# Copy order on ScalarE, key copies on GpSimd and TensorE sums in the last tile of a fused attention and mixture-of-experts layer

### Which function is being tuned?

```python
def layer(x, W_dq, W_uq, W_dkv, W_uk, W_uv, W_o, We, be, Wg, bg):   # x: (4, 512, 128) f32, 16 heads of 8
    h = layernorm(x)
    Q = heads((h @ W_dq) @ W_uq)
    K, V = heads((h @ W_dkv) @ W_uk), heads((h @ W_dkv) @ W_uv)
    x = x + merge(softmax(causal(Q @ K.T / sqrt(8))) @ V) @ W_o
    h = layernorm(x)
    gates, idx = top_k(softmax(h @ Wg + bg), 2)        # 8 experts, gates normalised to 1
    return x + sum(gates[k] * (h @ We[idx[k]] + be[idx[k]]) for k in (0, 1))
```

### What does the change do?

Five edits. ScalarE's copy of PV stands ahead of the exponential of the same step. GpSimd issues the 12 key transfers of rows 2 and 3 as well. Three stages move by one step: the query projection of row 2 earlier, its key projection and the transposes of row 3 later. Attention scores stay out of the bank SA2 for three steps more after the experts of rows 0 to 2. In the tail TensorE adds the eight weighted products of tile 1 and its residual, and four of the products of tile 3, which ScalarE weights; VectorE adds only twelve experts and that half sum; GpSimd sums only tile 0, once the last gates are done.

```diff
@@ -40,7 +40,6 @@
 NSM = 3
 NPR = 3
-NK = 2
 WARM = (10, 2, 2, 1)
@@ -48,8 +47,8 @@
-PREP = {2: dict(ln1=33, ln1_var=35, ln1_out=37, ln1_out2=38, xT=44, q=48, k=50, stack=53, v=92),
-        3: dict(ln1=57, ln1_var=59, ln1_out=61, ln1_out2=62, xT=64, q=68, k=72, stack=75, v=140)}
+PREP = {2: dict(ln1=33, ln1_var=35, ln1_out=37, ln1_out2=38, xT=44, q=47, k=51, stack=53, v=92),
+        3: dict(ln1=57, ln1_var=59, ln1_out=61, ln1_out2=62, xT=65, q=68, k=72, stack=75, v=140)}
@@ -220,7 +219,7 @@
         s_v = sem("v_copied")
         s_qs = [[sem(f"stacked_in{b}_{g}") for g in range(2)] for b in range(B)]
-        s_first = [[sem(f"k_parts_of_row{b}_in{g}") for g in range(2)] for b in range(2)]
+        s_first = [[sem(f"k_parts_of_row{b}_in{g}") for g in range(2)] for b in range(B)]
         s_smf = sem("max_bank_filled")
@@ -254,6 +253,9 @@
         s_acc = [sem("third_tile_experts_added"), sem("fourth_tile_experts_added")]
         s_acc2 = sem("last_tile_of_third_row_added")
+        s_adp = [sem("second_tile_summed_in_psum"), sem("fourth_tile_half_summed_in_psum")]
+        s_half = sem("fourth_tile_half_weighted")
+        s_ad = sem("second_tile_copied")
         s_o = [sem("even_tile_out"), sem("odd_tile_out")]
@@ -341,7 +343,7 @@
                 if u == NU - 1:
                     among = (0, 1, 3, 4)
-                elif any(MOE[1] - 2 <= n <= MOE[-1] + 2 for n in at):
+                elif any(MOE[1] - 2 <= n <= MOE[-1] + 5 for n in at):
                     among = (0, 1)
@@ -369,6 +371,9 @@
             return PROD[:, (T * b + t) % 2, :, :]
+        def half_products(e):
+            return PROD[:, 1, e, :]
+
         def expert_bank(b, k):
@@ -379,17 +384,13 @@
             return T * b + t - (b == B - 1)
-        def same_side(b, t):
-
-            return (T * b + t) // 2 - (b == B - 1 and t % 2)
-
         def nth(b):
...
         def stacked(b):
-            return 16 * (NDMA if b > 1 else len(PARTS))
+            return 16 * len(PARTS)
@@ -406,8 +407,7 @@
             for g in heads:
                 engine.wait_ge(s_qs[b][g], stacked(b))
-                if b < NK:
-                    engine.wait_ge(s_first[b][g], 16 * len(PARTS))
+                engine.wait_ge(s_first[b][g], 16 * len(PARTS))
@@ -442,9 +442,7 @@
                 for g in range(2):
                     for level in range(3):
-                        for o in range(2):
-                            if b >= NK or o == 0:
-                                spread(sp, b, level, o, g, s_qs[b])
+                        spread(sp, b, level, 0, g, s_qs[b])
@@ -455,8 +453,10 @@
                 elif (b, t) == (B - 2, T - 1):
                     sp.wait_ge(s_acc2, NE)
+                elif (b, t) == (B - 1, 1):
+                    sp.wait_ge(s_ad, 1)
                 else:
-                    sp.wait_ge(s_o[t % 2], same_side(b, t) + 1)
+                    sp.wait_ge(s_o[t % 2], (T * b + t) // 2 + 1)
                 sp.dma_start(out[b, t * P:(t + 1) * P, :], TOK[:, b, t, :]).then_inc(s_store, 16)
@@ -558,7 +558,7 @@
                 n = T * b + t
-                pr, o, v = products(b, t), n % 2, same_side(b, t)
+                pr, o, v = products(b, t), n % 2, n // 2
                 pool.wait_ge(s_me[0], summed(b, t) + 1)
@@ -591,10 +591,10 @@
             pool.memset(BEP[:, :], 0.0).then_inc(s_bz, 1)
             for now in range(NF * (NU + 1) + LAG):
-                if now == STACK1:
+                for b in [1] * (now == STACK1) + due("stack", now):
                     for g in range(2):
                         for level in range(3):
-                            spread(pool, 1, level, 1, g, s_first[1])
+                            spread(pool, b, level, 1, g, s_first[b])
                 for b in due("ln1_var", now):
@@ -611,8 +611,8 @@
                         expert_sums(b, k // 2)
             rstd(1, B - 1, HALVES[1])
-            for t in range(2):
-                expert_sums(B - 1, t)
+            pool.wait_ge(s_g, T * B)
+            expert_sums(B - 1, 0)
@@ -845,6 +845,17 @@
                 pe.matmul(expert_bank(b, k)[:, :], FT[:, b, t, :], WE[:, :, :].rearrange("p e n -> p (e n)")[:, cols],
                           start=False, stop=True).then_inc(s_mep[half], 1)
+
+            def add_products(n, bank, terms):
+
+                if n == 0:
+                    pe.wait_ge(s_me[0], summed(B - 1, 1) + 1)
+                    pe.wait_ge(s_me[1], summed(B - 1, 1) + 1)
+                else:
+                    pe.wait_ge(s_half, 1)
+                for i, term in enumerate(terms):
+                    last = pe.matmul(bank[:, 0:DO], ident[:, :], term, start=(i == 0), stop=(i == len(terms) - 1))
+                last.then_inc(s_adp[n], 1)
@@ -929,6 +940,8 @@
                 expert_biases(b, k)
                 experts(b, k)
+            add_products(0, SM[2], [products(b, 1)[:, e, :] for e in range(NE)] + [X[:, b, 1, :]])
+            add_products(1, SA[0], [half_products(e) for e in range(NE // 2)])
@@ -1062,14 +1075,14 @@
                     now = NF * (u + 1) + n
                     a = NF * u + n - LAG
+                    if a >= NF and a % NF == PV_STEP[-1] - NF + 1:
+                        copy_pv(a // NF - 1)
                     if a >= 0 and att_at(a // NF, a % NF) is not None:
...
                     if n == 1 and 0 <= u < NU:
                         shift_part(act, u, 1)
-                    if a >= NF and a % NF == PV_STEP[-1] - NF + 1:
-                        copy_pv(a // NF - 1)
                     if a == NF * (NU - 1) + LAST_HALF:
@@ -1103,7 +1116,16 @@
             top_exp(b, HALVES[1])
             weigh_all(b, 1)
-            act.wait_ge(s_acc[1], NE)
+            act.wait_ge(s_g, tiles(b, HALVES[1]))
+            act.wait_ge(s_mep[1], T * B)
+            act.wait_ge(s_o[1], T * (B - 1) // 2 - 1)
+            for e in range(NE // 2):
+                last = act.activation(half_products(e), expert_bank(b, 7)[:, e * DO:(e + 1) * DO], ACT.Copy,
+                                      scale=G[:, b, 3, 4 + e:5 + e])
+            last.then_inc(s_half, 1)
+            act.wait_ge(s_adp[0], 1)
+            act.copy(TOK[:, b, 1, :], SM[2][:, 0:DO]).then_inc(s_ad, 1)
+            act.wait_ge(s_acc[1], NE // 2 + 1)
             act.dma_start(out[b, (T - 1) * P:T * P, :], TOK[:, b, T - 1, :]).then_inc(s_store, 16)
@@ -1261,7 +1283,7 @@
                 dve.wait_ge(s_g, tiles(b, HALVES[1]))
                 for e in range(NE):
-                    for t in range(2, T):
+                    for t in range(2, T if e < NE // 2 else T - 1):
                         half, c = e // 4, e % 4
@@ -1270,6 +1292,9 @@
                                                  scalar=G[:, b, t, e:e + 1], in1=TOK[:, b, t, :] if e else X[:, b, t, :],
                                                  op0=ALU.mult, op1=ALU.add).then_inc(s_acc[t - 2], 1)
+                dve.wait_ge(s_adp[1], 1)
+                dve.wait_ge(s_acc[1], NE // 2)
+                dve.tensor_tensor(TOK[:, b, T - 1, :], SA[0][:, 0:DO], TOK[:, b, T - 1, :], ALU.add).then_inc(s_acc[1], 1)
```

### What does the profiler show before the change?

How to read it: one execution, slowest core, us unless ns; L and a number is a source line. 1 busy time by engine, 2 the same in 40 slices (tenths; PEclk the granted TensorE clock), 3 DMA queues, 4 the chain that set the end, 5 groups by cost and what they waited for, 6 DMA issues and landing times.

```text
span 222.7 us, 6919 instructions
## 1 busy us (share of the span) xinstructions
PE 197.5 (89%) x2736; PEld 99.2 (45%) x2736; DVE 162.5 (73%) x481; ACT 121.4 (55%) x269; POOL 76.5 (34%) x118
## 2 busy tenths in 40 slices
PE   7989997897989789899998898999979799998980
PEld 2453443353344346553443565435345454456430
DVE  5557979876997698799748788975788752037886
ACT  3383003465746546757668557676675457873260
POOL 7389990102212200104555010055450100635163
PEclk9999998599999999999999999999999979999998
DMA  5255642364222422200000000000000000000001
GB/s 144 59 148 138 143 121 99 105 169 89 76 95 87 125 83 97 86 2 3 16 12 18 15 3 4 3 12 16 18 12 3 3 4 3 12 15 1 12 12 47
DMA packets 16847, 11.74 MB, mean 53 GB/s; under 512 B 4432, under 2 KB 16432, under 8 KB 16816
## 3 DMA queue, kind: packets, MB, share of 16 engines
q1 hardware_dynamic: 15072, 9.58, 15.2%
q0 software_dynamic: 768, 1.57, 2.5%
q10 hardware_dynamic: 976, 0.16, 0.4%
HBM read 1.73 MB, written 1.05 MB: 12 GB/s over the span
## 4 chain that ended last, share of the span: by engine, by line
PE 53%; DVE 29%; ACT 5%; issue 5%; POOL 5%; ACTq 1%; DVEq 0%; POOLq 0%
DVE MX L1154 12%; PE PV L765 10%; PE SM L694 5%; PE SA L846 4%; PE M L846 4%; PE SA L743 3%; PE SA L638 3%; PE SA L737 3%; DVE TOK L1134 3%; PE SM L688 3%; POOL RS L539 3%; PE M L659 2%; DVE ST L1116 2%; PE M L780 2%; DVE TOK L1270 2%
## 5 line engine op out<-in xcount | busy, mean ns | idle before, releaser
L1154 DVE TENSOR_REDUCE MX<-SM 128x1 f32<-128x512 f32 (+5 forms) x192 | 98.4, 551 | 23.3 <-PE SM L694 22.6
L982 ACT ACTIVATE PR<-SA 128x512 f32<-128x512 f32 x136 | 77.6, 601 | 51.9 <-PE SA L743 47.1
L694 PE MATMUL SM<-KS,QS 64*64 64x64 bf16 (+7 forms) x512 | 57.4, 290 | 0.0
L743 PE MATMUL SA<-QS,KS 64*64 64x64 bf16 (+5 forms) x504 | 46.8, 287 | 0.0
L688 PE MATMUL SM<-MSK,identb 64*64 64x64 bf16 (+1 forms) x384 | 41.5, 216 | 3.7 <-DVE MX L1154 3.4
L765 PE MATMUL PV<-PR,VB 128*32 128x256 f32 (+7 forms) x544 | 41.2, 415 | 0.0
L564 POOL TENSOR_TENSOR PROD<-PROD 128x512 f32<-128x512 f32 x11 | 14.0, 1272 | 54.6 <-ACT PROD L1019 53.9
L737 PE MATMUL SA<-MSK,identb 64*64 64x128 bf16 (+2 forms) x272 | 29.9, 230 | 2.5 <-DMA QS<-SH 1.6
L737 PEld LDWEIGHTS SA<-MSK,identb 64*64 64x64 bf16 x272 | 13.8, 108 | 34.8 <-ACT PR L982 19.2
L539 POOL TENSOR_TENSOR RS<-VE,mhalf 128x4 f32<-128x4 f32 (+1 forms) x9 | 8.6, 950 | 52.4 <-DVE VE L1124 52.3
L688 PEld LDWEIGHTS SM<-MSK,identb 64*64 64x64 bf16 x384 | 19.6, 105 | 15.0 <-DVE MX L1154 10.6
(11 more groups left out here) (159 smaller groups left out, 249.8 us busy)
## 6 DMA issues: line engine op xcount, KB each, us to landing
QS<-PT SPq DMA_DIRECT2D x48, 64.0 KB, 2.1
KS<-PT POOLq DMA_DIRECT2D x24, 64.0 KB, 2.2
KS<-PT SPq DMA_DIRECT2D x24, 64.0 KB, 2.1
X<-in_L_attn_x_dram SPq DMA_DIRECT2D x4, 256.0 KB, 3.4
QS<-ZR SPq DMA_DIRECT2D x8, 128.0 KB, 3.0
KS<-ON SPq DMA_DIRECT2D x8, 128.0 KB, 2.7
out_dram<-TOK SPq DMA_DIRECT2D x15, 64.0 KB, 1.5
WE<-in_L_ffn_We_dram SPq DMA_DIRECT2D x1, 512.0 KB, 5.3
```

Source lines behind the costliest of these rows:

```text
L694: last = pe.matmul(bank[SUB * s:SUB * s + SUB, SUB * c * j:SUB * c * (j + 1)], QS[k, b, h, SUB * i:SUB * c], KS[k, b, h, 0:SUB * c], start ...
L743: last = pe.matmul(bank[SUB * s:SUB * s + SUB, at:at + SUB * n], KS[k, b, h, SUB * i:SUB * i + SUB], QS[k, b, h, SUB * q:SUB * (q + n)], s ...
L982: act.activation(PR[:, turn_of % NPR, q:q + m, 0:w], att_bank(u, t)[:, :].rearrange("p (j w) -> p j w", j=m), ACT.Exp, scale=SCALE).then_i ...
L1154: dve.tensor_reduce(MX[:, u % 2, q:q + m, c - 1], SM[F % NSM][:, 0:m * SUB * c].rearrange("p (j w) -> p j w", j=m), AX.X, ALU.max).then_in ...
```

### What were the times without the change?

| | |
|---|---|
| time, median of 3 (lowest, highest) | 227.5 us (224.49, 228.72) |
| the profiled execution: time / span | 224.5 / 222.7 us |
| busy: PE, DVE, ACT, POOL | 89%, 73%, 55%, 34% |
| chain that ended last | PE 53%, DVE 29%, ACT 5%, POOL 5%, issue 5% |
| mean granted clock of TensorE | 0.974 of full speed |
| tail, VectorE's 16 last adds (L1270) | 216.44 to 220.66 us, one every 0.26 us |
| tail, TensorE's last expert product | ends at 216.27 us |
| VectorE's L1212, L1225, L1233, L1237, for the last row's tiles 0 and 1 / tiles 2 and 3 | 0.26+0.16+0.26+0.17 / 1.31+0.39+0.53+0.43 us |

### What did the forecast say?

Steady part bound by TensorE, waiting in order behind VectorE, ScalarE and layer norm; tail by VectorE's gates and adds. Terms -1.7 - 1.2 + 2.0 + 0.2 = -0.7 us; with copies worth more, 227.5 to 226.3 us, range 222.8 to 229.0.

### Faster or slower?

Slower: a run takes 1.3% more time than it did.

The changed kernel took 229.5 us (median of 20; 227.24 to 233.02) beside 227.35 us for the kernel before: the ratio is 1.013, with a 95% interval of 1.010 to 1.017. By this ratio it is slower by 3.0 us. The medians of all executions differ by 2.15 us; the ratio leaves out, for both kernels, the slow executions, those over 1.5% above the kernel's fastest. The forecast was 226.3 us, a slight gain.

A forecast was written before the change was run, and what follows sets the result against it.

The forecast's parts named there:

- the sum of tile 0: Tail: with GpSimd's sum held until the gates are done, the four gate groups take 0.85 us instead of 2.66, 1.8 less.
- the stall at 2.0 us: Row 3's reciprocal root behind row 2's key transfers on GpSimd: VectorE stalls 3 us, three max banks hide part; 2.0 lost.
- The tail at 1.7 us: End of the kernel: shorter gates and fewer VectorE adds, last add near 218.7 us at the earliest; end about 1.7 us earlier.
- The copy ahead of the exponential, with SyncE's lighter queue, at 1.2 us: Transposes of OT wait less for ScalarE's copy, some 1.5 us at most; SyncE issues shift rows sooner; together 1.2 us gained.
- The two-bank stretch: Attention scores confined to two banks for longer: costs a few tenths, entered in the sum as 0.2 us lost.
- the copies: Copies worth a little more than counted: the reason given for forecasting 226.3 us from 227.5 with a sum of -0.7.
- strongest way to slower: Stall passed on in full, two-bank stretch costing 1 us in each of three rows, tail giving nothing: ends near 232.5 us.

### Why was the prediction wrong?

**The main cause.** The change gives GpSimd 12 key transfers of row 2, 6.07 us of its time, and places them ahead of a reciprocal root of 1.04 us on which row 3's layer norm waits. GpSimd works in order, so the root starts at 68.16 us though its input is ready at 65.15; VectorE stands for 3.15 us, the score banks stay full, and TensorE stands behind it for 3.00 us. The kernel before with this handover alone was slower by 0.95% (0.6 to 1.3%). The changed kernel with only these 12 transfers moved behind the root took 224.69 us, a ratio of 0.984 (0.979 to 0.990) to the kernel before, where the changed kernel itself gave 1.011 and 1.013 in two comparisons. With all key transfers of rows 2 and 3 back on SyncE and the rest of the change kept the ratio was 0.976. So the same instructions in another place on one engine are worth more than the whole measured loss.

**What the forecast had right.** It named this stall, put GpSimd's transfers at 6.03 us (6.07 measured) and VectorE's wait at 3 us (3.15). It also held that the sum of tile 0, once it waits for the gates, would give back 1.8 us of VectorE's gate arithmetic: the four groups went from 2.66 to 0.85 us. Two sentences of the Trainium skill bear on these points. "GPSIMD Engine Reference", section 1, has GpSimd's access to SBUF shared with VectorE, with contention for VectorE instructions with two SBUF inputs; the trace agrees for the comparisons, 1.31 us beside a GpSimd add and 0.26 without. "Perfetto Trace Analysis", under "DMA Instruction — SWDGE (GPSIMD)" of the Trainium skill, says that the slice of such a transfer ends when GpSimd has written the descriptors and not when the data has moved; the trace agrees in that the 12 slices last 6.07 us in a row and the root starts 0.02 us after them, while a transfer takes 2.4 us to land.

**The step that failed: the stall at 2.0 us.** The forecast had VectorE stall for 3 us and three score banks absorb a third of it. They absorbed nothing that lasted: VectorE stopped at 66.09 us and TensorE 1.2 us later, but then for 3.00 us. Take the stretch between two marks, ScalarE's copy of the row maxima's shift in one half row and in the next (turn 1 to turn 2): the changed kernel took 25.56 us for it and the kernel before 20.63, 4.9 us more; with the transfers behind the root it was 21.27. So the stall is worth 4.3 us there, twice the term; a second profile of the changed kernel gives 5.0 us, and the handover alone, against the kernel before, 4.5. Of the 4.3 us, 3.0 are TensorE's idle time; the rest goes with its clock. In all three profiles with the stall (the changed kernel twice, the handover alone) TensorE was granted half clock for 6.8 us of this stretch; without the stall it was 0 or 3.4 us. Not all of the 6.8 us is the stall's: in the changed kernel's first profile 3.4 us of it began at 63.8 us, before TensorE stood idle, as they did at 63.2 us with the transfers behind the root, and 3.4 us more began at 70.5 us, just behind the idle time. In the other two profiles the 6.8 us are one piece that begins inside the idle time. From 70 to 75 us the changed kernel did 57 matmul rows at 0.66 of the clock, the kernel before 80 and the kernel with the transfers behind the root 93, both at full clock. That the idle time brings the low clock is what these profiles agree on, not what one of them proves: half-clock stretches of 3.4 us also lie elsewhere, in kernels without the stall.

The executions' times size the stall less closely than these marks. The handover alone cost 2.2 us (1.4 to 2.9), of which the very end of the span has some part (below), and putting the transfers behind the root in the changed kernel gained about 6 us, by two comparisons in which the kernel before itself differed by 0.6%.

**A term left out: the moved stages.** The forecast counted them as nothing. The query projection one step earlier puts VectorE's subtraction for it ahead of its part of the shift, and turn 1 comes 0.89 us later (18.68 to 19.57 us after turn 0). From there to turn 2 it is another 0.64 us (20.63 to 21.27), which goes with 3.4 us at half clock. In the changed kernel's first profile turn 1 comes a further 1.35 us late, and not in its second: in the first a half-clock stretch lies from 46.6 to 50.0 us, where TensorE was busy without a gap, and in the second its place is 39.9 to 43.3 us, in a part where TensorE has idle time to spare (busy for 3.73 of the 5 us from 40 us on in the first profile, at full clock). With the moved stages alone the time was not higher (ratio 0.990), so this is local and small beside the stall.

**A term left out: the very end.** From VectorE's last add to the end of the span it was 2.0 us before and 2.9 us after. With the handover alone it was 3.1 us, and with the keys back on SyncE 2.0 us: this 0.9 us comes with GpSimd's longer list of transfers too. Which instruction it is, the profile doesn't tell.

**The tail at 1.7 us.** It gave 1.16 (18.69 to 17.53 us from the last copy of PV to the last add). The forecast left 2.4 us from TensorE's last expert to the last add (216.27 to 218.7 us). It was 2.94 us, because the 13 small products alone took 3.1 us, the first of them begun 0.16 us before the last expert ended.

**The copy ahead of the exponential, with SyncE's lighter queue, at 1.2 us.** The copy gave 0.94 us by the traces, the lighter queue nothing, and the kernel with the copy order alone was 1.1% faster (0.2 to 2.0%). The transposes' wait for that copy fell from 2.6 to 0.4 us, but the same transposes' wait for VectorE to read the bank that they fill rose from 1.4 to 2.5 us, so part of what was removed had only hidden another wait. The two-bank stretch, counted as a loss of 0.2 us, goes with a gain of about 0.7 us; this was argued from differences between profiles.

**The sum.** The forecast's terms give -0.7 us, which is 226.8 us; the 0.5 us that it took off beyond them, for "the copies", had no row. By the profiles the sum reads: 4.3 for the stall with its clock, 0.9 and 0.6 for the moved stages and 0.9 at the end, against 0.9 for the copy, 0.7 for what is likely the banks and 1.2 in the tail, together 3.9 us slower. The two spans differ by 4.0 us: the half-clock stretch at 46.6 us adds 1.35 us, and one in the last turn of the kernel before, which the changed kernel does not have, takes off 1.2. The measured ratio makes it 3.0 us (2.2 to 3.9). The forecast's gains of 2.9 us came to 2.8, partly by luck, as 0.7 of them are likely the banks', which it had counted as a loss; and it had less than half of the one loss that decided. A stall passed on in full was the first part of its strongest way to slower, and that part came true.

### What carries over to other kernels?

Before work is handed to an idle engine, look at what stands behind it in that engine's list: a share of 34% busy says nothing of one 1 us instruction on which a busier engine waits within the next 6 us. Place such batches right behind that instruction, not ahead of it; here this alone turned a loss of over 1% into a gain of 1.6% (1.0 to 2.1%). When a stall is priced, price TensorE's granted clock behind it as well. Where TensorE is the bound, as here, do not count on banks of slack to make part of a stall vanish: three of them only put off its start, by 1.2 us.

### What did the runs show of the hardware?

The kernel before took 224.38 to 229.63 us in 20 executions. Over the 23 executions that ran beside the experiments, on two chips, its time tends to go with TensorE's mean granted clock: 224.5 and 224.7 us at 0.974, 226.2 to 229.0 at 0.962, 227.4 to 229.3 at 0.953 to 0.955. A single profile can therefore hide or add about 1 us by where a half-clock stretch falls; the same marks read in several profiles tell that from what a change does. Beside a GpSimd add, VectorE's small tensor-tensor instructions with both operands in SBUF took 2 to 5 times as long (1.31 against 0.26 us for a pair, 0.39 against 0.16 for one), while a tensor-scalar and a reciprocal beside the same adds kept 0.16 and 0.17 us, and the scalar-tensor-tensor adds, which read one operand from PSUM, kept their 0.34 us.
